# Sinkhorn and LSTM in passes over 32 steps: the first pass projects x only in its first four steps

## The diff under test

In the first pass, steps 0 to 3 only project x and add the bias; their z, h of zero, x1 and turned x are stored as before. There are no gates, cells, h or recurrent products in them, and none of the latter in step 4 either, whose state before it is zero. The semaphores of what is left out are raised at once by the same numbers. Steps 5 to 31 are as before. The casts of Wh stand at other places in the order of ScalarE and VectorE.

```diff
+    FREE = 4
@@ SyncE
-                            if s == 0:
+                            if s <= FREE:
                                 sp.wait_ge(cleared, 2)
@@ ScalarE
-                        round_w(KC)
-                        first_step(0, 0, 0, start=True, behind_squash=lambda: round_w(KC + 2))
-                        first_step(1, 0, 1)
-                        steps(act, 2, L - 2, first_step)
+                        act.sem_inc(first.gates_ready, HB * FREE)
+                        act.sem_inc(first.squashed, 2 * FREE)
+                        for s in range(FREE):
+                            take_xt(s + 2, s // 2 + 1, s % 2)
+                            if s >= 2:
+                                round_w(KC + 2 * s - 4)
+                        first_step(FREE, FREE // 2, 0)
+                        first_step(FREE + 1, FREE // 2, 1)
+                        steps(act, FREE + 2, L - 2, first_step)
@@ VectorE
-                        dve.memset(ht[:, 0, :, :].bitcast(F32), 0.0).then_inc(cleared, 1)
-                        dve.sem_inc(first.ht_ready, 4)
+                        dve.memset(ht[:, :, :, :].bitcast(F32), 0.0).then_inc(cleared, 1)
+                        dve.sem_inc(first.ht_ready, 4 + 2 * FREE)
+                        dve.sem_inc(first.mult_ready, 4 * FREE)
+                        dve.sem_inc(first.cell_ready, 2 * FREE)
+                        dve.sem_inc(first.h_ready, 2 * FREE)
                         for k in range(1, KC, 2):
                             round_w(k)
-                        split_x(0, 0)
-                        dve.wait_ge(bias_in, 16)
-                        for b in range(HB):
-                            add_bias(0, 0, 0, b)
-                        form_p(2, 1, 0)
-                        split_x(1, 1)
-                        dve.wait_ge(cleared, 2)
-                        first_cells(0, 0, 0, False, c_start)
+                        split_x(0, 0)
+                        dve.wait_ge(bias_in, 16)
+                        for s in range(FREE + 1):
+                            if s == 1:
+                                dve.wait_ge(cleared, 2)
+                            for b in range(HB):
+                                add_bias(s, s // 2, s % 2, b)
+                            form_p(s + 2, s // 2 + 1, s % 2)
+                            split_x(s + 1, 1 - s % 2)
                         for k in range(KC + 1, KC + HB, 2):
                             round_w(k)
-                        form_p(3, 1, 1)
-                        form_p(4, 2, 0)
-                        first_step(1, 0, 1)
-                        steps(dve, 2, L - 4, first_step)
+                        first_cells(FREE, FREE // 2, 0, False, c_start)
+                        split_x(FREE + 2, 0)
+                        for b in range(HB):
+                            add_bias(FREE + 1, FREE // 2, 1, b)
+                        form_p(FREE + 3, FREE // 2 + 1, 1)
+                        first_cells(FREE + 1, FREE // 2, 1, False, cell)
+                        form_p(FREE + 4, FREE // 2 + 2, 0)
+                        form_p(FREE + 5, FREE // 2 + 2, 1)
+                        steps(dve, FREE + 2, L - 4, first_step)
@@ TensorE
-                        pe.sem_inc(first.h_turned, 2)
+                        pe.sem_inc(first.h_turned, 2 + 2 * FREE)
+                        def project_only(s, j):
+                            pe.wait_ge(first.xt_hi_ready, s + 1)
+                            for b in range(HB):
+                                pe.wait_ge(first.pre_ready, 4 * s - 4 + b + 1)
+                                for k in range(KC):
+                                    last = pe.matmul(z[:, b, :], xt_hi[:, j, k, :], columns(wx_hi, k, b), start=(k == 0),
+                                                     stop=(k == KC - 1))
+                                last.then_inc(first.summed, 1)
-                        first_ahead(0, 0, start=True)
+                        for s in range(1, FREE + 1):
+                            project_only(s, s % 2)
+                            turn_x(s + 1, 1 - s % 2)
+                        first_ahead(FREE, 0)
                         for k in range(KC, KC + HB):
                             pe.wait_ge(w_rounded[k % 2], k // 2 + 1)
-                        first_step(1, 0, 1)
-                        steps(pe, 2, L - 2, first_step)
+                        first_step(FREE + 1, FREE // 2, 1)
+                        steps(pe, FREE + 2, L - 2, first_step)
```

More of the change, by code:

```diff
@@ L826, in _, with first_step @@
                         take_xt(1, 0, 1)
-                        def first_step(s, i, j, xt=True, last=False, start=False, behind_squash=None):
+                        def first_step(s, i, j, xt=True, last=False):
                             for b in range(HB):
@@ L831, in first_step @@
                             squash(first, s, 0)
-                            if xt and not start:
+                            if xt:
                                 take_xt(s + 2, i + 1, j)
@@ L1495, in _, with first_ahead @@
                                 turn_x(1, 1)
-                        def first_ahead(s, j, xt=True, start=False):
+                        def project_only(s, j):
[6 more added lines that the diff above has]
+                                last.then_inc(first.summed, 1)
+                        def first_ahead(s, j, xt=True):
                             pe.wait_ge(first.xt_hi_ready, s + 2)
@@ L1505, in first_ahead @@
                                 project_hi(s + 1, 1 - j, b)
-                            if start:
-                                turn_x(s + 2, j)
                         def first_step(s, i, j, xt=True):
```

## The program it belongs to

```
x: 2 x 2048 x 512; r: 2 x 2048; c: 2 x 512; Wx, Wh: 512 x 2048; b: 2048    (all f32)

K = exp(-x / 0.1), normalised per batch
31 times: v = c / (K^T u);  u = r / (K v)         (Sinkhorn, with a test of convergence)
x1 = x + u * K * v^T

xz = x1 @ Wx + b
for t in 0..2047:                                 (state h from c, cell from 0)
    i, f, o, g = split(xz[t] + h @ Wh);  i, f, o = sigmoid;  g = tanh
    cell = f * cell + i * g
    h = o * tanh(cell)
    hs[t] = h
out = x1 + hs
```

## The kernel as it stood

| what | value |
|---|---|
| median of 3 runs | 1529.97 us (1526.96 to 1531.67) |
| profiled execution | 1530.49 us, its span 1528.7 us |
| PE (TensorE matmul) busy | 1453.8 us, 95% of the span |
| DVE (VectorE) busy | 991.9 us, 65% |
| ACT (ScalarE) busy | 631.9 us, 41% |
| POOL (GpSimd) busy | 250.3 us, 16% |
| recurrent products (L1461), 1904 of them | 401 ns each by their records |
| projection of the first pass (L1444), 496 of them | 400 ns each by their records |

### One profiled run, no edit

How to read it: one execution, slowest core, us unless ns; L and a number is a source line. 1 busy time by engine, 2 the same in 40 slices (tenths; PEclk the granted TensorE clock), 3 DMA queues, 4 the chain that set the end, 5 groups by cost and what they waited for, 6 DMA issues and landing times.

```text
span 1528.7 us, 33504 instructions
## 1 busy us (share of the span) xinstructions
PE 1453.8 (95%) x11845; PEld 998.9 (65%) x11845; DVE 991.9 (65%) x2483; ACT 631.9 (41%) x1721; POOL 250.3 (16%) x374
## 2 busy tenths in 40 slices
PE   3699999999879999999999999999999999999997
PEld 3544444444457777777788888887777777666664
DVE  7766666666667777776545545555777777744445
ACT  7811010101245555554334334334555555544444
POOL 0011111111212232110222221111111111111111
PEclk8799999999899999999999999999999999999999
DMA  5021111112588888877777777776999997666664
GB/s 234 8 84 41 55 48 48 55 41 62 235 313 303 303 304 305 303 281 275 296 270 275 279 275 278 272 280 253 319 313 322 311 318 274 224 224 239 239 241 149
DMA packets 99968, 342.01 MB, mean 224 GB/s; under 512 B 11358, under 2 KB 11366, under 8 KB 75232
## 3 DMA queue, kind: packets, MB, share of 16 engines
q1 hardware_dynamic: 98352, 331.66, 60.9%
q10 hardware_dynamic: 1584, 9.96, 1.6%
HBM read 183.52 MB, written 157.29 MB: 223 GB/s over the span
## 4 chain that ended last, share of the span: by engine, by line
PE 82%; DVE 9%; DMA 4%; ACT 3%; issue 1%; SPq 1%; POOL 0%; ACTq 0%; DVEq 0%; POOLq 0%
PE z L1461 28%; PE z L1386 11%; PE z L1398 10%; PE z L1449 7%; PE z L1450 7%; PE z L1444 7%; PE z L1578 5%; PE p_s L1438 2%; PE p_b L1438 2%; PE z L1457 2%; DVE gates L1090 2%; DVE gates L1092 1%; DVE w_raw L1085 1%; DVE h L1102 1%; ACT turned L741 1%
## 5 line engine op out<-in xcount | busy, mean ns | idle before, releaser
L1461 PE MATMUL z<-weights,ht 128*128 128x512 f32 x1904 | 487.0, 401 | 3.7 <-DVE weights L1058 2.1
L1461 PEld LDWEIGHTS z<-weights,ht 128*128 128x128 f32 x1904 | 339.5, 188 | 107.4 <-DVE ht L1109 27.4
L804 ACT ACTIVATE gates<-z_old 128x384 f32<-128x384 f32 x256 | 132.0, 516 | 261.9 <-DVE z_old L1074 205.8
L1449 PE MATMUL z<-lows,xt 128*128 128x512 f32 x512 | 205.7, 402 | 0.0
L1450 PE MATMUL z<-weights,xt 128*128 128x512 f32 x512 | 200.2, 391 | 0.0
L1386 PE MATMUL z<-k_part,u_parts 128*3 128x512 bf16 x2976 | 169.5, 379 | 1.9 <-ACT turned L741 1.9
L1398 PE MATMUL z<-turned,v_parts 128*3 128x512 bf16 x2976 | 169.2, 379 | 0.0
L1074 DVE TENSOR_TENSOR z_old<-z,z_old 128x512 f32<-128x512 f32 x128 | 79.5, 683 | 118.3 <-PE z L1461 118.3
L667 POOL TENSOR_TENSOR g_new<-g_old,ht 128x512 f32<-128x512 f32 x54 | 70.2, 1299 | 455.9 <-PE z L1461 455.9
L809 ACT ACTIVATE gates<-cell 128x256 f32<-128x256 f32 x240 | 100.6, 419 | 100.7 <-DVE cell L1097 100.6
L1090 DVE TENSOR_TENSOR gates<-gates,cell 128x256 f32<-128x256 f32 x232 | 98.3, 424 | 54.8 <-ACT gates L805 54.8
(11 more groups left out here) (149 smaller groups left out, 1840.6 us busy)
## 6 DMA issues: line engine op xcount, KB each, us to landing
z_old<-z_scratch SPq DMA_DIRECT2D x88, 1024.0 KB, 4.8
z_scratch<-z_old SPq DMA_DIRECT2D x64, 1024.0 KB, 4.6
z_scratch<-w_raw SPq DMA_DIRECT2D x24, 1024.0 KB, 10.6
g_old<-g_scratch SPq DMA_DIRECT2D x88, 256.0 KB, 3.1
xt_scratch<-xt SPq DMA_DIRECT2D x32, 512.0 KB, 2.9
g_scratch<-g_new SPq DMA_DIRECT2D x56, 256.0 KB, 3.0
turned<-in_x_dram SPq DMA_DIRECT2D x8, 1024.0 KB, 12.0
e_step<-in_x_dram SPq DMA_DIRECT2D x32, 256.0 KB, 2.7
```

What stands on the lines that cost most here:

```text
L804: nc.scalar.activation(gates[:, b, 0:3, :], opened[:, 0:3, :], ACT.Sigmoid)
L1449: pe.matmul(z[:, b, :], xt_hi[:, j, k, :], columns(wx_lo, k, b), start=(k == 0), stop=False)
L1461: last = pe.matmul(z[:, b, :], ht[:, j, 2 * q + k, :], columns(wh_hi, 2 * q + k, b), start=(starts and q + k == 0), stop=(q + k == 2))
```

## Forecast, written ahead of the run

Transfers were taken to bound the start of the first pass, TensorE its even steps; an earlier step 5 with nothing given back made 1530.0 - 7.5 = 1522.5 us, range 1513 to 1528 us.

## On the chip

Change in run time: -0.21%.

| what | before | after |
|---|---|---|
| median of 20 runs | 1529.13 us (1526.40 to 1531.67) | 1525.66 us (1522.74 to 1528.33) |
| ratio after to before, 95% interval | | 0.9979 (0.9973 to 0.9985) |
| span of the profiled execution | 1528.7 us | 1523.8 us |
| recurrent products | 1904 | 1840 |

The kernel is 3.5 us faster, by 0.21%. The two profiled executions lie 4.9 us apart, so a sum read from their traces may miss the medians by some 1.4 us.

What follows compares the result with a forecast made beforehand.

Steps and rivals of the forecast that it cites:

- A step without recurrence waits for its transfers, 7.5 to 8 us: First pass, steps without recurrence: loads of x wait for the store from the same buffer, behind z's 1 MB store; 7.5 to 8 us.
- The figure from the rate alone: First pass, steps without recurrence: about 2.6 MB at 397 GB/s takes 6.6 us, against about 4.3 us of projection.
- By TensorE alone step 5 would start about 20 us sooner: First pass: without some 17 us of recurrent products and the idle time between, step 5's recurrence would start about 20 us sooner.
- The recurrence of step 5 starts at 464 us instead of 471.8: First pass: with transfer waits and exposed casts and copies counted, step 5's recurrence was estimated at 464 us instead of 471.8.
- The casts of Wh ahead of the cells cost some 2 us: VectorE in the first pass: casts of Wh now lie ahead of the cells of step 4, some 2 us against the gain.
- Nothing is given back later, since an even step leaves a quarter of the DMA rate free: First pass after step 5's recurrence: the whole gain is kept, since even steps leave a quarter of the DMA rate free.

## Review

### Why the prediction was right in its direction and wrong in its size

The change leaves the gates, cells, h and recurrent products out of steps 0 to 3 of the first pass, and the recurrent products out of step 4. Forecast were 1522.5 us and a 72% chance of a gain over 0.3%. Measured were 1525.66 us, a gain of 3.5 us or 0.21%. The time lay in the range of 1513 to 1528 us; the gain was less than half of the 7.5 us forecast.

**The main cause: waits for transfers, and not TensorE's work, set the time of the shortened steps, so only 8.9 us were won by step 5; and 4.1 of these went back in steps 5 to 7, where GpSimd's adds fell on VectorE's cell updates.** The change removes 64 recurrent products, and TensorE is busy for 15.9 us less. But a step without recurrence still took 8.3 us (projections from 421.92 to 455.16 in four steps) where its 16 products take 3.9 us, as VectorE waited 4.7, 7.5 and 2.5 us for the store of z of two steps before. With only 8 KB of each of these 1 MB stores kept, the changed kernel took 1519.49 us, 6.2 us less, and the step 7.0 us. With the full stores issued by ScalarE's queue instead of SyncE's it took 1522.75 us, 2.9 us less (an interval that only just touches that of the changed kernel), and other waits for transfers came in their place. The bytes count, then, and so does the order of the one queue. The kernel before with the same stores cut gained 3.8 us too, and in both kernels the cut brought step 5 forward by 4.9 us. So this limit was there before the change, in the gaps of its steps 1 and 2, and the bytes of z alone do not explain why the change won no more: with them cut in both kernels it still won 9.6 us at step 5, counted from the start of the pass, as without the cut.

**"A step without recurrence waits for its transfers, 7.5 to 8 us."** Right in kind and nearly in size (8.3 us). The figure from the rate alone, 2.6 MB at 397 GB/s in 6.6 us, was too low, in part because the stores stood in order in one queue: the z of step 1 was ready at 428.2 us, issued at 440.12 and landed by 446.50, and with these stores issued by ScalarE's queue the step took 7.7 us (421.99 to 452.95 in four steps). A store of 8 KB in the same place took 6.4 us from issue to landing. The Trainium skill, page "DMA: Bandwidth & Descriptors", section on queues, rings and completion order, says that a completion is written only after every earlier write of that DMA engine. The trace of that small store fits this: behind other transfers it took 6.4 us, where the quickest of the four such stores took 3.9 us.

**"By TensorE alone step 5 would start about 20 us sooner."** The sum was low: four times 4.3 us of products and TensorE's idle times of 2.46, 2.10 and 4.39 us between 421.68 and 439.96 us, all in the kernel before, make some 26 us. The forecast did not use it.

**"The recurrence of step 5 starts at 464 us instead of 471.8."** It started at 462.84. Step 1's projection to step 5's recurrence took 40.92 us against 50.10: 12.5 us were won up to the projection of step 5, and 3.3 us lost behind it, where the cells of step 4 are bare.

**"The casts of Wh ahead of the cells cost some 2 us."** VectorE spent 3.08 us on them. With them moved to where the engines idle, step 5 began 1.9 us sooner and the kernel took 1523.38 us, 2.3 us less, again with an interval that only just touches that of the changed kernel.

**"Nothing is given back later, since an even step leaves a quarter of the DMA rate free." This is the step that failed.** Steps 5 to 7 took 29.91 us against 25.81 before, so 4.1 us of the 8.9 went back, and refilling the transfers does not explain it: with 4 MB of stores left out the same three steps still took 28.86 us. The product of e, u and v for step 7 stands behind the bias adds of step 5 (it ends at 468.4 us). It thereby also stands in the chain ahead of the cells of step 5. GpSimd's add for x1 waits for this product, SyncE's queue waits for that add, the transfers fall to 188 GB/s from 465 to 475 us and rise to 394 GB/s in the next 10 us, and x comes late. GpSimd's adds thereby leave the place beside VectorE's bias adds, which read PSUM, and fall on its cell updates, which read two tiles in SBUF: 0.42 us became 1.5 us four times and 0.94 us once in three steps, in a chain that has 0.13 us of slack in an even step. TensorE idled 1.09, 0.84 and 1.89 us for h and 0.20 us for x, 4.0 us in all.

That this collision is real was shown by itself: in the kernel before, with GpSimd's adds released by the gates and nothing else changed, the kernel took 1556.31 us in one run, 26.9 us more, with steps of 10.0 to 10.2 us instead of 8.6. That the order brings it about here was shown in part: with that one product moved ahead of the bias adds, the three steps took 27.76 us, 2.15 us less, and the first of them had no stretched operation any more. Of the 1.9 us still given back there, 0.9 us was a lower granted clock (0.59 from 462.5 to 465.5 us) after TensorE had idled 3.70 us. The move also took the product's own 0.74 us out of the chain. The kernel then took 1524.46 us, 1.2 us less, a difference that the intervals do not separate. The Trainium skill, page "SBUF — State Buffer", section "Who interferes with whom", says that a Vector instruction with two inputs in SBUF contends with a GpSimd instruction that reads SBUF, and that with at most one such input, outside its two-port modes, it does not; the section "Summary: rules for kernel authors" says that the second to issue fully blocks until the first finishes. The traces agree: the bias adds from PSUM kept their pace beside the same adds of GpSimd in the even steps, and an operation of 0.42 us that meets an add of 1.3 to 1.5 us takes up to 1.5 us.

The account in the two traces: 12.5 us won in the steps without recurrence, 3.3 us lost ahead of the recurrence of step 5, 4.1 us lost in steps 5 to 7, which leaves 5.1 us. The last recurrence of the pass starts 5.06 us sooner, the span is 4.9 us shorter, and the medians differ by 3.5 us. The difference between the last two is one of single executions and is not explained further.

What stays open: no run took all transfers from the first steps, so how much of the 8.3 us is bytes and how much is the chain of store, load, add, turn and copy is known only from the two parts above. The other queue and the moved casts were not tried in the kernel before, so how much of their gain belongs to this change is not known. No run kept GpSimd off the cell updates in the changed kernel altogether.

### What to carry to other kernels

Before work is left out of a few steps, ask what else those steps must do at their new pace: here each still moved 2.6 MB through one queue in order, and 17 us of removed recurrence shortened the approach to step 5 by only 9 us. A tuned steady state also has phases: an engine off the critical path may be doing its work in the one place where it disturbs nobody, and a change that shifts its release by a few microseconds puts it onto the critical chain. So read, beside the waits, the durations of the same operation in the steps behind the change: a mean that rises from 0.42 us is a cost that no list of waits shows.

### What the runs showed of the hardware that was not expected

- VectorE's operations on two SBUF operands (128 x 256, f32) went from 0.42 us to as much as 1.51 us beside GpSimd's add (128 x 512, f32, 1.3 us alone), while its bias adds with one operand in PSUM kept their 0.6 to 0.7 us beside the same add.
- Stores of 8 KB in a loaded queue took 3.9 to 6.4 us from issue to landing, the longest about as long as the stores of 1 MB there (a median of 6.6 us between 420 and 465 us).
- After TensorE had idled 4.38 us for step 3, its next 16 products took 6.71 us instead of 3.91; the granted clock was 0.58 in the window from 445 to 455 us, so much of it ran at 1.2 GHz instead of 2.4. In the changed kernel it was mostly hidden, as the bias add of step 4 waited for the store of z until 452.70 us. With the product for step 7 formed earlier, the lower clock fell on the chain: after 3.70 us of idling the recurrence of step 5 took 4.90 us instead of 3.99.
